# Attention rebuilt: weighing in three float32r passes, first scores over 128 rows, one maximum per 900 columns, q and k split by pairs, bias streamed per head

### What does this kernel compute?

```python
q, k, v = heads(x_seq @ w_q + b_q), heads(x_seq @ w_k + b_k), heads(x_seq @ w_v + b_v)
bias = (dist_bias[dist_idx] + dir_bias[dir_idx]).transpose(2, 0, 1)
scores = jnp.einsum('bhid,bhjd->bhij', q, k) / jnp.sqrt(jnp.float32(DK))
attn = jax.nn.softmax(scores + bias[None], axis=-1)
ctx = jnp.einsum('bhij,bhjd->bhid', attn, v)
...
attn_out = _layer_norm(ctx @ w_o + b_o + x_seq, ln1_g, ln1_b)
h = jax.nn.gelu(attn_out @ w1 + b1, approximate=False)
out = _layer_norm(h @ w2 + b2 + attn_out, ln2_g, ln2_b)
```

### Which lines change?

The probabilities and the values are each split into an upper and a lower float32r part, and the weighing makes three passes (upper by upper, lower values by upper probabilities, upper values by lower probabilities). ScalarE writes the upper part of each tile of probabilities (`p_hi`) behind its exponential, GpSimd the lower one (`p_lo`). The first scores use 128 rows, as the second ones do, and VectorE takes one maximum over 900 columns. q and k are split once for a pair of heads, and six DMAs per head (`pack`) copy the parts to where the matmuls read them. The bias lies in a ring of three heads and is loaded for each head and image. The tables that place first scores, projections and splits are new, and a tile is weighed three tiles after its scores. The diff is cut; `lower_v` and `upper_v` split a tile of v as `lower_probs` and the upper copy do, and the feed-forward part is the same.

```diff
...
-        bias = sb("bias", [TILE, NH, WINDOW])
+        PROJECTIONS = 2 * PAIRS
+        FULL_RING, HI_RING, LO_RING = 3, 4, 3
+        BIAS_RING = 3
...
+        bias = sb("bias", [TILE, BIAS_RING, WINDOW])
...
+        probs = sb("probs", [TILE, FULL_RING, S])
+        p_hi = sb("p_hi", [TILE, HI_RING, S], F32R)
+        p_lo = sb("p_lo", [TILE, LO_RING, S], F32R)
...
+        PROJECT = {(0, 0): (0, 1), (0, 1): (1, 1), (1, 7): (0, 2), (2, 0): (1, 2), (3, 7): (0, 3), (4, 0): (1, 3),
+                   (7, 0): (0, PAIRS), (7, 2): (1, PAIRS)}
+        SPLIT = {(0, 3): 1, (2, 3): 2, (4, 3): 3, (7, 4): PAIRS}
+        SEVEN = [((0,), ()), ((1,), ()), ((2,), ()), ((3,), ()), ((4,), ()), ((5,), (6,)), ((7,), ()), ((), ())]
+        SIX = [((), ()), ((0,), ()), ((1,), (2,)), ((3,), ()), ((4,), (5,)), ((6,), ()), ((7,), ()), ((), ())]
+        FIVE = [((), ()), ((), ()), ((0,), (1,)), ((2,), (3,)), ((4,), (5,)), ((6,), ()), ((7,), ()), ((), ())]
+        NONE = [((), ())] * TILES
+        FIRST = [FIVE, SEVEN, SIX, SEVEN, SIX, SEVEN, SEVEN, NONE]
+        LAG = 3
+        FIRST_V = [[], [0], [1], [2, 3], [4], [5, 6], [7], []]
...
+                def load_bias(h):
+                    for a in range(ROWS):
+                        o = (ROWS - 1 - a) * GRID
+                        sp.dma_start(bias[a * GRID:(a + 1) * GRID, h % BIAS_RING, :], dram["skew"][h, :, o:o + WINDOW])\
+                          .then_inc(bias_landed[h % BIAS_RING], 16)
+                def pack(b, h):
+                    s, r, c = h % 2, DK * (h % 2), h // 2
+                    sp.wait_ge(pair_hi, b * PROJECTIONS + (2 * c + 2))
+                    sp.wait_ge(pair_lo, b * PROJECTIONS + (2 * c + 2))
+                    for to, what, i in ((k_hilo[0:DK, s], qk_hi, 1), (k_hilo[DK:P, s], qk_lo, 1),
+                                        (q_hi2[0:DK, s, 0:S], qk_hi, 0), (q_hi2[DK:P, s, 0:S], qk_hi, 0),
+                                        (k_hi1[0:DK, s], qk_hi, 1), (q_lom[0:DK, s, 0:S], qk_lo, 0)):
+                        sp.dma_start(to.bitcast(F32), what[r:r + DK, i].bitcast(F32)).then_inc(packed[s], 16)
                 sp.dma_start(b_qk[:, 0], dram["b_q"]).then_inc(small_landed, 16)
                 sp.dma_start(b_qk[:, 1], dram["b_k"]).then_inc(small_landed, 16)
...
-                        sp.wait_ge(v_ready, b * TILES + (TILES + 1))
-                        sp.wait_ge(qk_ready, b * (2 * PAIRS) + (2 * PAIRS + 1))
-                        load_pair(0)
-                        with sp.Fori(0, KC) as k:
-                            sp.dma_start(x_lo[:, bass.ds(k, 1)].rearrange("p a n -> p (a n)").bitcast(F32),
-                                         dram["x_t"][bass.ds(k * P, P), bass.ds(b * S + S, S)]).then_inc(x_landed, 16)
+                    for h in range(NH):
+                        if h + 1 < NH:
+                            if h == 0:
+                                sp.wait_ge(scores_ready, b * STEPS)
+                            else:
+                                sp.wait_ge(scores_ready, b * STEPS + TILES * h)
+                            pack(b, h + 1)
+                        if 0 < h < NH - 2 or has_next and h:
...
+                def lower_pair(b, c):
+                    for i in range(2):
+                        pool.wait_ge(pair_hi, b * PROJECTIONS + (2 * c + i + 1))
+                        nc.gpsimd.tensor_tensor(qk_lo[:, i], qk_f[:, i], qk_hi[:, i].bitcast(F32),
+                                                ALU.subtract).then_inc(pair_lo, 1)
...
+                def lower_probs(b, h, t):
+                    s, m = TILES * h + t, tile_rows(t)
+                    pool.wait_ge(upper_done, b * STEPS + (s + 1))
+                    pool.wait_ge(pv_done, b * STEPS + (s - LO_RING + 1 + BASE))
+                    nc.gpsimd.tensor_tensor(p_lo[0:m, s % LO_RING], probs[0:m, s % FULL_RING],
+                                            p_hi[0:m, s % HI_RING].bitcast(F32), ALU.subtract).then_inc(lower_done, 1)
...
+                def upper_pair(b, c):
+                    if b is not 0 or c:
+                        act.wait_ge(packed[1], b * (PAIRS * 96) + c * 96)
+                    for i in range(2):
+                        act.wait_ge(qk_staged, b * PROJECTIONS + (2 * c + i + 1))
+                        nc.scalar.activation(qk_hi[:, i], qk_f[:, i], ACT.Copy).then_inc(pair_hi, 1)
...
                 def exponentials(b, h, t):
-                    s = TILES * h + t
-                    act.wait_ge(biased, b * STEPS + (s + 2))
-                    a = probs[0:tile_rows(t), s % RING]
+                    s, m = TILES * h + t, tile_rows(t)
+                    act.wait_ge(biased, b * STEPS + (s + 1))
+                    a = probs[0:m, s % FULL_RING]
                     nc.scalar.activation(a, a, ACT.Exp).then_inc(exped, 1)
+                    act.wait_ge(pv_done, b * STEPS + (s - HI_RING + 1 + BASE))
+                    act.wait_ge(exped, b * STEPS + (s + 1))
+                    nc.scalar.activation(p_hi[0:m, s % HI_RING], a, ACT.Copy).then_inc(upper_done, 1)
...
                 def first_max(b, h, t):
...
+                        dve.wait_ge(bias_landed[h % BIAS_RING], b * (loads * ROWS * 16) + (h // BIAS_RING + 1) * ROWS * 16)
                     top = (SHIFTS - ROWS + 1 - ROWS * t) * GRID + GRID - 1
-                    for n in range(2):
-                        dve.wait_ge(first_ready, b * (2 * STEPS) + (2 * (TILES * h + t) + n + 1))
-                        dve.sem_inc(first_seen, 1)
-                        nc.vector.tensor_tensor_reduce(s1[0:TILE, n, 0:HALF], s1[0:TILE, n, 0:HALF], window(h, TILE, top)[:, n],
-                                                       1.0, -3e38, ALU.add, ALU.max, half_maxima[:, n, t:t + 1]).then_inc(maxed, 1)
...
                 def add_bias(b, h, t):
                     s, m = TILES * h + t, tile_rows(t)
-                    dve.wait_ge(scores_ready, b * STEPS + (s + 2))
-                    if s >= RING:
-                        dve.wait_ge(pv_done, b * STEPS + (s - RING + 2))
+                    dve.wait_ge(scores_ready, b * STEPS + (s + 1))
+                    dve.wait_ge(lower_done, b * STEPS + (s - FULL_RING + 1 + BASE))
                     top = ROWS * (TILES - 1 - t) * GRID + S - 1
-                    nc.vector.tensor_tensor(halves(probs[0:m, s % RING, :]), st[s % 2][0:m, :, 0:HALF], window(h, m, top),
+                    nc.vector.tensor_tensor(halves(probs[0:m, s % FULL_RING, :]), st[s % 2][0:m, :, 0:HALF], window(h, m, top),
                                             ALU.add).then_inc(biased, 1)
...
                 def first_scores(b, h, t):
                     s = h % 2
                     if t == 0:
-                        pe.wait_ge(head_hi, b * NH + (h + 1))
...
-                            pe.wait_ge(max_spread, b * NH + (h + 1))
+                        pe.wait_ge(packed[s], b * (PAIRS * 96) + (h // 2 + 1) * 96)
+                        pe.wait_ge(qk_staged, b * PROJECTIONS + min(2 * ((h + 1) // 2 + 1), PROJECTIONS))
...
+                        mm = nc.tensor.matmul(s1[0:TILE, n, 0:HALF], q_hi2[:, s, t * TILE:(t + 1) * TILE],
+                                              k_hilo[:, s, n * HALF:(n + 1) * HALF], start=True, stop=True)
+                    mm.then_inc(first_ready, 1)
...
+                    pe.wait_ge(maxed, b * STEPS + TILES * (h + 1))
...
                 def scores(b, h, t):
                     s, m, i = h % 2, tile_rows(t), TILES * h + t
+                    if i < 2:
+                        pe.wait_ge(v_taken, b * TILES + TILES)
...
+                def weigh_values(b, h, t):
+                    m, i = tile_rows(t), TILES * h + t
+                    if i == 0:
+                        pe.wait_ge(v_lo_done, b * TILES + TILES)
+                    if t == 0:
+                        pe.wait_ge(ctx_copied, b * NH + (h + BASE))
+                    pe.wait_ge(upper_done, b * STEPS + (i + 1))
+                    for v in (v_hi, v_lo):
+                        for n in range(2):
+                            nc.tensor.matmul(ct[0:DK + 1, n, 0:HALF], v[0:m, t, h], p_hi[0:m, i % HI_RING, n * HALF:(n + 1) * HALF],
+                                             start=(t == 0 and v is v_hi), stop=False)
+                    pe.wait_ge(lower_done, b * STEPS + (i + 1 + BASE))
                     for n in range(2):
...
+                def values(b, first, late):
+                    for t in range(TILES):
+                        project_v(b, t)
+                        if late:
+                            weigh_values(*late.pop(0))
+                        for i in first[t]:
+                            first_scores(b, 0, i)
+                    turn_max(b, 0)
...
...
...
                                 turn_max(b, h + 1)
...
+                                    pe.wait_ge(x_split, b * KC + KC)
...
+                                first_scores(b, h + 1, j)
                     if has_next:
```

(205 more changed lines are left out.)

165 lines of the change are left out of this document (64 added, 101 removed).

### Where does the old version spend its time?

How to read it: one execution, slowest core, us unless ns; L and a number is a source line. 1 busy time by engine, 2 the same in 40 slices (tenths; PEclk the granted TensorE clock), 3 DMA queues, 4 the chain that set the end, 5 groups by cost and what they waited for, 6 DMA issues and landing times. The chain is left out here.

```text
span 3920.0 us, 47489 instructions
## 1 busy us (share of the span) xinstructions
PE 3669.2 (94%) x15250; PEld 2493.1 (64%) x15250; DVE 1969.6 (50%) x4148; ACT 1380.0 (35%) x1859; POOL 899.1 (23%) x632
## 2 busy tenths in 40 slices
PE   1699999999999999999999967999999999999998
PEld 0455554555555555545555536888888888888887
DVE  1276456565574664664655644443443444344343
ACT  1144344344343443443443433332332233233222
POOL 0012012112111121121111114333334333333331
PEclk9899999999999999999999988999999999999999
DMA  4401000010010010010100032111111111111110
GB/s 122 107 19 38 27 29 30 26 48 22 27 37 19 27 40 27 19 40 27 48 17 18 20 94 76 39 38 45 30 41 42 37 38 38 45 30 43 44 33 16
DMA packets 81248, 153.15 MB, mean 39 GB/s; under 512 B 23532, under 2 KB 48364, under 8 KB 75892
## 3 DMA queue, kind: packets, MB, share of 16 engines
q1 hardware_dynamic: 75312, 131.95, 11.9%
q10 hardware_dynamic: 5776, 19.17, 1.8%
HBM read 115.13 MB, written 35.96 MB: 39 GB/s over the span
## 5 line engine op out<-in xcount | busy, mean ns | idle before, releaser
L595 PE MATMUL ct<-probs,v 120*65 120x450 f32 (+1 forms) x2048 | 887.0, 549 | 4.8 <-ACT ctx_sb L389 4.8
L383 ACT ACTIVATE probs<-probs 120x900 f32<-120x900 f32 (+1 forms) x512 | 488.3, 954 | 1061.0 <-DVE probs L464 1058.9
L464 DVE TENSOR_TENSOR probs<-st,bias 120x900 f32<-120x900 f32 (+1 forms) x512 | 555.9, 1092 | 529.2 <-PE st L583 525.3
L442 DVE CUSTOM_DVE_ANT_0 s<-s,bias 120x450 f32<-120x450 f32 x1024 | 622.5, 649 | 157.4 <-PE s L557 153.2
L323 POOL TENSOR_TENSOR q_lom<-q_f,q_hi 64x900 fp32r<-64x900 f32 x64 | 134.7, 2105 | 1937.6 <-ACT k_hi L373 1937.6
L987 DVE TENSOR_TENSOR h_lo<-g,h_hi 128x360 fp32r<-128x360 f32 x320 | 190.8, 596 | 747.1 <-ACT h_hi L914 747.1
L909 ACT ACTIVATE g<-h_ps,b_col 128x360 f32<-128x360 f32 x320 | 179.9, 562 | 1022.5 <-PE h_ps L1090 1022.5
L595 PEld LDWEIGHTS ct<-probs,v 120*65 120x65 f32 (+1 forms) x2048 | 252.3, 136 | 343.9 <-issue 314.5
L1090 PE MATMUL h_ps<-parts_hi,w_hi 128*128 128x360 f32 x1280 | 418.1, 327 | 4.9 <-issue 4.9
L1090 PE MATMUL h_ps<-parts_hi,w_lo 128*128 128x360 f32 x1280 | 419.0, 327 | 0.0
L1090 PE MATMUL h_ps<-parts_lo,w_hi 128*128 128x360 f32 x1280 | 416.7, 326 | 0.0
(11 more groups left out here) (97 smaller groups left out, 4708.5 us busy)
## 6 DMA issues: line engine op xcount, KB each, us to landing
w_qk<-qk_weights SPq DMA_DIRECT2D x32, 1024.0 KB, 5.0
x_lo<-x_t SPq DMA_DIRECT2D x32, 450.0 KB, 6.5
ctx<-ctx_sb ACTq DMA_DIRECT2D x64, 225.0 KB
res<-x SPq DMA_DIRECT2D x20, 720.0 KB, 5.8
c_raw<-ctx SPq DMA_DIRECT2D x80, 180.0 KB, 2.3
c_inv<-inverse SPq DMA_DIRECT2D x160, 90.0 KB, 2.7
out<-res SPq DMA_DIRECT2D x20, 720.0 KB, 4.7
bias<-skew SPq DMA_DIRECT2D x4, 1687.5 KB, 27.4
```

Source lines behind the costliest of these rows:

```text
L383: nc.scalar.activation(a, a, ACT.Exp).then_inc(exped, 1)
L442: nc.vector.tensor_tensor_reduce(s1[0:TILE, n, 0:HALF], s1[0:TILE, n, 0:HALF], window(h, TILE, top)[:, n], 1.0, -3e38, ALU.add, ALU.max, h ...
L464: nc.vector.tensor_tensor(halves(probs[0:m, s % RING, :]), st[s % 2][0:m, :, 0:HALF], window(h, m, top), ALU.add).then_inc(biased, 1)
L595: mm = nc.tensor.matmul(ct[0:DK + 1, n, 0:HALF], v[0:m, t, h], probs[0:m, i % RING, n * HALF:(n + 1) * HALF], start=(t == 0), stop=(t == T ...
```

### What were the times without the change?

| what | value |
|---|---|
| median of 3 runs | 3927.83 us (3925.87 to 3927.95) |
| profiled execution, span | 3920.0 us |
| PE, busy | 3669.2 us (94%) |
| DVE, busy | 1969.6 us (50%) |
| ACT, busy | 1380.0 us (35%) |
| POOL, busy | 899.1 us (23%) |
| exponential, 120x900 (L383) | 954 ns each, 512 times |
| stretch 1350 to 1600 us: PE, DVE, ACT, POOL busy | 245.56, 155.76, 100.86, 40.67 us |

### What was predicted before the run?

The prediction took TensorE's in-order queue, through matmul spacing, to set attention's time. It summed 3928 - 155 - 90 - 15 + 100 + 25 to about 3793 and took 3790 us, likely between 3650 and 3940.

### Faster or slower?

Run time went up by 6.3%.

The kernel became slower: 4175.12 us (4169.81 to 4178.89) against 3926.85 us in the same comparison, a ratio of 1.0635 (95% interval 1.062 to 1.065). 3790 us had been predicted. The profiled execution took 4168.1 us. The feed-forward part begins 247 us later than before (its first matmul of L1069, now L1119, at 2615.8 us instead of 2368.7 us), so the whole loss lies ahead of it.

The account below looks back on a forecast made before the run.

Parts of the forecast that it names:

- 100 us: Six copies per head: four heads of each image wait 3 us, over 32 heads, adding near 100 us.
- The saving of 155 us in the weighing: Attention weighing: six float32r passes need about 1.2 us per tile against 1.52 us, about 155 us less over 512 tiles.
- The 90 us for the maxima: VectorE's maxima: one instruction replaces two halves of 649 ns, and one wait per tile goes; 90 us less.
- the prediction's other terms: Besides the copies: weighing 155 us, maxima 90 us and first image 15 us less, GpSimd 25 us more.
- The 15 us for the first image: Start of the first image: waiting for one head of bias rather than eight saves some 15 us.
- The path named as the strongest way to be slower: GpSimd's subtraction and copies run longer, the chain fills its three buffers, TensorE waits in most tiles; about 4020 us.
- the 25 us allowed for it: GpSimd, at 2.1 us per tile, falls behind where it also splits a pair or x; perhaps 25 us more.
- the deeper first scores: First scores in attention: the deeper ones cost the same columns, hence nothing.

### Why was the prediction wrong?

The main cause of the loss is the six SBUF copies that bring a head's q and k into place, asked for too soon by TensorE's in-order queue. With the copies left out the kernel took 3910.9 us, against 4175.1 us with them and 3927 us before: they cost 264 us, more than the whole loss of 248 us. The sum of the prediction was too low by 382 us; 164 of these lie with the copies, for which 100 us had been counted, and 218 with its other terms.

- **The copies were seen, but the wait for them was mis-sized.** The prediction put 100 us on them: 6 to 7 us of transfer, asked for 4 us after its start, so 3 us of waiting for 32 heads. The transfer was judged well: at 196 to 209 GB/s, with the DMA engines full, the 1.38 MB take some 6.7 us. But the first scores of a head start 8.5 to 9.1 us after its first copy is issued, because about 1 us passes until the DMA engines are full (an estimate, from a share of 0.24 between 1420 and 1422 us) and the landing comes later still, which no run takes apart. And TensorE runs dry 3.0 us after that issue, not 4. So the 32 waits are 5.5 to 6.1 us long, 186 us together, and eight more of 1.0 to 2.1 us, one for the first head of each image, which the prediction did not count, make it 201.7 us.
- **A term was missing: the clock behind the wait.** After each of the 32 long waits the granted clock is 0.50 for some 3 us of matmuls (two take 0.95 us in place of 0.57). With 768 matmuls on constant operands put into the waits the kernel became 60 us faster, 4115.2 us, and its mean clock rose from 0.947 to 0.974. Idle time and slow clock, 202 and 60 us, account for the copies' 264 us. The Trainium skill's page "TensorE: Matmul & The Clock Gate", in "What's actually happening", says that "the default state is throttled, and activity releases the throttle". The run with work put into the waits agrees.
- **It is the order more than the traffic.** With the same copies, but the first scores of four heads moved behind the third tile, the kernel took 4014.6 us: the wait for the copies fell from 202 to 32 us, while 53 us were given back in waits for maxima. Nor do the copies lengthen the other waits: TensorE waited 139.7 us for maxima with them and without them.
- **The saving of 155 us in the weighing was real in spacing and only partly in time.** Matmuls of the new passes do follow each other every 0.2 us. Without the copies, putting one plain float32 product back cost 91 us, not 150: TensorE's waits for the maxima, the copied context and the spread maxima shrank by 47 us beside it.
- **The 90 us for the maxima did not come, because there was no such wait to save.** The prediction took them from 251 us in which weight loads sat idle behind the maxima. The weight loads run beside the matmuls, and the matmuls of the same line had waited 16.9 us for maxima in the whole run before, in the one wait of the first image. The single instruction takes 1.1 us, near the 1.2 us assumed, but now TensorE idles 139.7 us behind the maxima: it may refill `s1` only when all 900 columns are read. Where the scores and the weighing of a tile both lie between two first scores, none of 216 in the trace waited; the 140 us come from the places in the table where only one of the two lies between them (84 us), or nothing or a projection of v (56 us). Without the copies, going back to two halves left 103 us of these waits and took 3917 against 3911 us, so that change alone gained nothing near 90 us.
- **Where the rest went.** Without the copies the kernel should by the prediction's other terms (155 + 90 + 15 - 25) have been 235 us below the one before, and was 17 us below, which is the 218 us named above. Of these the runs give 64 to the weighing (155 less 91) and 90 to the maxima, while GpSimd took 20 us less than allowed. The remaining 84 us are tied to no single change. The waits tell of them only in sum: TensorE's waits in attention other than for copies add up to 53 us before and to 235 us without the copies (the maxima, the spread maxima ahead of 16 projections, the context's copy), 182 us more, and a granted clock of 0.97 instead of 0.99 between 140 and 2300 us is worth some 40 us (an estimate, 2% of 2160 us). These waits were not removed one by one.
- **The 15 us for the first image are borne out in part.** TensorE's wait of 16.9 us while the bias of eight heads landed is gone, but five waits of 1.4 us for maxima stand in its place.
- **The path named as the strongest way to be slower was the wrong one.** It let GpSimd's subtraction fall behind until TensorE waits in most tiles. The subtraction took 2.12 us per tile, close to the 2.1 us assumed, and held TensorE for 4.8 us in the whole run; the 25 us allowed for it were too many. That each head's bias is loaded anew shows in no large wait of TensorE, and the deeper first scores cost nothing that the spacing shows.

The row on which the reading of the 90 us rests, from the page of the kernel before (matmuls of the first scores: busy us, mean ns, idle us before them, and what ended most of it):

```profile
L557 PE MATMUL s<-k_hilo,q_hi 64*120 64x450 f32 x1024 | 353.5, 417 | 26.0 <-DVE half_maxima L442 16.9
```

### What carries over to other kernels?

When work moves from a compute engine to DMA copies, compare two times from the moment the slot becomes free: until the last copy has landed, first issue included, and until the in-order consumer asks. If the consumer asks first, place other work of its queue in between. Price a stall of TensorE as its length plus the slow clock behind it. Idle time of the weight loads is nothing to be saved where the matmuls beside them do not wait. A gain in matmul spacing should be checked against the handshakes that the engine then meets sooner.

### What did the runs show of the hardware?

The clock's price let more work take less time: 768 matmuls of 450 columns made the execution 60 us shorter. In the first 3 us after each of the 32 waits of 5.5 to 6.1 us the granted clock was 0.50; after seven waits of 2.0 to 2.1 us it was 0.50 twice and 1.00 five times. Copies from SBUF to SBUF moved 196 to 209 GB/s with the DMA engines full, while loads of x and of weights from memory in the same kernel moved 403 to 416 GB/s at the same share:

```profile
1536.00:1538.00 2.00, 2.00 (x11) 1.53 (x10) 2.00 (x2) 0.88 (x1) 1.35 (x1) 1.00 0.97 410
1538.00:1540.00 2.00, 2.00 (x10) 1.02 (x9) 1.71 (x4) 1.46 (x3) 0.72 (x1) 1.00 0.99 403
1540.00:1542.00 2.00, 1.57 (x8) 1.02 (x6) 1.08 (x3) 1.91 (x3) 1.66 (x2) 1.00 1.03 416
```

The Trainium skill's page "DMA: Bandwidth & Descriptors", in "Where 436 GB/s comes from", gives a ceiling of 435 GB/s for the SBUF's ports. The loads came near it; the copies stayed at half of it, and no run here shows why.

The half clock also appeared without copies, after shorter waits: at 1280 us of that run a pair of matmuls took 0.95 us after idle times of 0.27 and 1.41 us, and the granted clock from 1280 to 1282 us was 0.50. Stretches such as this one enter that kernel's mean of 0.97.
